# A recommendation tower on one core: five tables of 12,500 rows summed on chip in place of two, with the loads reordered and the loops unrolled

**Profiler page.** How to read it: one execution, slowest core, us unless ns; L and a number is a source line. 1 busy time by engine, 2 the same in 40 slices (tenths; PEclk the granted TensorE clock), 3 DMA queues, 4 the chain that set the end, 5 groups by cost and what they waited for, 6 DMA issues and landing times.

```text
span 252.5 us, 4210 instructions
## 1 busy us (share of the span) xinstructions
PE 165.9 (66%) x1438; PEld 145.4 (58%) x1438; DVE 151.7 (60%) x411; ACT 85.6 (34%) x165; POOL 150.4 (60%) x164
## 2 busy tenths in 40 slices
PE   0050777404003056989899899999199929997992
PEld 0020111104003045989899889999199929997992
DVE  4300140999596319989979987871668085676420
ACT  0002999970000612224234144242125113423511
POOL 4877637774677710277777778777777777720000
PEclk9999999999855555999999999999979988999999
DMA  5999633489994433211311411413111311120000
GB/s 107 238 226 231 174 135 140 150 294 229 228 306 124 135 138 131 110 53 26 29 29 26 26 26 28 26 27 22 27 28 27 22 26 26 27 16 3 0 0 0
DMA packets 10813, 22.82 MB, mean 90 GB/s; under 512 B 4753, under 2 KB 5521, under 8 KB 9545
## 3 DMA queue, kind: packets, MB, share of 16 engines
q1 hardware_dynamic: 5221, 17.14, 23.4%
q0 software_dynamic: 4864, 4.99, 13.0%
q10 hardware_dynamic: 717, 0.56, 1.0%
HBM read 22.67 MB, written 0.01 MB: 90 GB/s over the span
## 4 chain that ended last, share of the span: by engine, by line
POOL 34%; DMA 25%; issue 12%; DVE 10%; SPq 8%; PE 7%; POOLq 1%; ACT 0%; DVEq 0%
POOL grows L304 34%; DMA stage<-medium 17%; DMA rows<-gathered 7%; SPq L267 4%; PE ps L828 3%; DVE sums L481 3%; PE ps L844 2%; DMA grows<-gathered,index 2%; DVE sums L465 1%; DVE s_raw L505 1%; SPq L271 1%; SPq L269 1%; PE ps L854 1%; PE ps L815 1%; DVE sums L659 1%
## 5 line engine op out<-in xcount | busy, mean ns | idle before, releaser
L304 POOL DMA_INDIRECT grows<-gathered,index x152 | 148.6, 978 | 47.0 <-issue 43.9
L828 PE MATMUL ps<-z_hi,w_hi 128*128 128x256 f32 x192 | 58.3, 304 | 13.4 <-DVE z_lo L626 12.6
L828 PE MATMUL ps<-z_lo,w_hi 128*128 128x256 f32 x192 | 56.1, 292 | 0.0
L828 PE MATMUL ps<-z_hi,w_lo 128*128 128x256 f32 x192 | 55.9, 291 | 0.0
L828 PEld LDWEIGHTS ps<-z_hi,w_hi 128*128 128x128 f32 x192 | 38.8, 202 | 15.1 <-DVE z_lo L626 13.0
L828 PEld LDWEIGHTS ps<-z_lo,w_hi 128*128 128x128 f32 x192 | 38.9, 202 | 0.0
L828 PEld LDWEIGHTS ps<-z_hi,w_lo 128*128 128x128 f32 x192 | 38.6, 201 | 0.0
L744 PE MATMUL ps<-quot,onehot_w 92*128 (+2 forms) x32 | 17.3, 631 | 24.9 <-DMA onehot_w<-c_onehot 14.7
L770 PE MATMUL ps<-blocks,hot 128*128 128x128 bf16 (+2 forms) x384 | 25.0, 228 | 12.4 <-DVE blocks L497 12.4
L770 PEld LDWEIGHTS ps<-blocks,hot 128*128 (+5 forms) x384 | 23.4, 107 | 12.6 <-DVE blocks L497 12.6
L576 DVE COPY_PREDICATED ps<-bits,ps 128x224 f32<-128x224 int32 (+5 forms) x75 | 26.7, 356 | 0.0
(11 more groups left out here) (76 smaller groups left out, 236.3 us busy)
## 6 DMA issues: line engine op xcount, KB each, us to landing
rows<-rows_a SPq DMA_DIRECT2D x5, 1024.0 KB, 46.5
stage<-medium SPq DMA_DIRECT2D x2, 1562.5 KB
rows<-gathered SPq DMA_DIRECT2D x5, 625.0 KB
grows<-gathered,index POOLq DMA_INDIRECT x152, 3.5
rows<-rows_b SPq DMA_DIRECT2D x2, 960.0 KB, 11.5
stage<-w SPq DMA_DIRECT2D x1, 1280.0 KB
rows<-rows_b SPq DMA_DIRECT2D x1, 640.0 KB, 13.3
stage<-w SPq DMA_DIRECT2D x1, 512.0 KB
```

Source lines behind the costliest of these rows:

```text
L304: nc.gpsimd.indirect_dma_start(out=grows[:, s, t, j, :], out_offset=None, in_=gathered[j], in_offset=bass.IndirectOffsetOnAxis(ap=index[:, ...
L828: ins = nc.tensor.matmul(ps[:, B_H1 + m // 2, m % 2 * CHUNK:(m % 2 + 1) * CHUNK], w[0:n, kc, to], v[0:n, kc, :], start=kc == 0 and m % 2 = ...
```

**Starting point.**

| what | value |
|---|---|
| time, median of 3 executions | 256.06 us (255.23 to 256.95) |
| span of the profiled execution, first to last instruction | 252.5 us |
| TensorE matmul busy | 165.9 us (66%) |
| VectorE busy | 151.7 us (60%) |
| GpSimd busy | 150.4 us (60%) |
| ScalarE busy | 85.6 us (34%) |
| HBM read | 22.67 MB |
| mean granted TensorE clock | 0.916 of full speed |
| chain that ended last | GpSimd 34%, DMA 25%, issue 12%, VectorE 10% |

**Task.**

```python
e = jnp.stack([tbl_0[ids[:, 0]], ..., tbl_38[ids[:, 38]]], axis=1)    # (2048, 39, 64)
s = jnp.sum(e, axis=-1)                                               # (2048, 39)
z = s[:, _ROW] * s[:, _COL]                                           # all 741 pairs of fields
h = jnp.concatenate([z, dense_ctx], axis=1)                           # + 16 dense columns
h = jnp.maximum(h @ W_top1 + b_top1, 0.0)                             # 757 x 512
h = jnp.maximum(h @ W_top2 + b_top2, 0.0)                             # 512 x 256
y = h @ W_top3
```

**Patch.** Five medium tables are dense instead of two: the first from chunk 1 on, two from chunk 2 on, two from chunk 3 on. All eight tables of 12,500 rows start as gathered fields, so that a chunk c gathers `NGAT - dense(c)` fields per tile, with NGAT 11 where it was 10. The indirect DMA issues are 22, 20 and 16 for chunks 0 to 2 and 12 for each later chunk, 118 in all (152 before). A medium table is laid out as 98 rows on each of 128 partitions (100 on 125 before). The small tables are loaded first, then the weights, then the five medium tables in turn into two buffers, each when its buffer is free.

```diff
-MR, MQ = 100, 125
-NM = 1
+MR = 98
+DENSE_FROM = [1, 2, 2, 3, 3]
+NM = len(DENSE_FROM)
...
+            for m in range(NM):
+                if m == 0:
+                    sp.wait_ge(rows_used, NG)
+                elif m == 1:
+                    sp.wait_ge(w_lo_ready, NZ + 1)
+                else:
+                    sp.wait_ge(med_used, 2 * NP * (m - 1))
+                for i in range(2):
+                    sp.dma_start(med_in[m % 2][:, i * MH * DIM:(i + 1) * MH * DIM],
+                                 medium[m, i, :, :]).then_inc(ld_med[2 * m + i], 16)
...
+                for t in range(TPC):
+                    for j in range(dense(c), NGAT):
                         nc.gpsimd.indirect_dma_start(
```

```diff
+            def late_step(c):                                  # VectorE
+                pieces = [(m, p) for m in range(NM) if DENSE_FROM[m] == c + 1 for p in range(2 * NP)]
+                if c:
+                    hidden_rest(c - 1)
+                else:
+                    weights_rest(0)
+                    dve.wait_ge(ld_small_w, 16 * NSW)
+                for k in range(NZ):
+                    products(c, k)
+                    if c == 0:
+                        weights_rest(k + 1)
+                    else:
+                        tables_in(c, pieces[k:k + 1])
+                    products_rest(c, k)
+                tables_in(c, pieces[NZ if c else 0:])
+                pick_next(c + 1)
...
+            def pick_next(c):
+                pick_levels(c, 0, 0, 7)
+                pick_out(c, 0)
+                sum_gathered(c)
+                pick_levels(c, 1, 0, 7)
+                pick_out(c, 1)
+                cut_step_sums(c)
...
+            def late_step(c):                                  # TensorE
+                transpose_sums(c)
+                select(c, 0)
+                if c:
+                    layer2(c - 1)
+                select(c, 1)
+                layer1(c, 0)
+                if c:
+                    layer3(c - 1)
+                select(c, 2)
+                layer1(c, 1)
+                layer1(c, 2)
+                look_up(c + 1, 0)
+                look_up(c + 1, 1)
```

More of the change, by code:

```diff
@@ L49 @@
 MEDIUM = [f for f, v in enumerate(VOCABS) if v == 12500]
-MR, MQ = 100, 125
-NM = 1
+BIG = [f for f, v in enumerate(VOCABS) if v == 125000]
+MR = 98
+MH = MR // 2
 MPITCH = 128
-DENSE_MEDIUM = MEDIUM[:NM]
-GATHERED = MEDIUM[NM:] + [f for f, v in enumerate(VOCABS) if v == 125000]
+DENSE_FROM = [1, 2, 2, 3, 3]
+NM = len(DENSE_FROM)
+MCENTER = 64
+GATHERED = MEDIUM + BIG
 NGAT = len(GATHERED)
-ORDER = SMALL + DENSE_MEDIUM + GATHERED
+ORDER = SMALL + GATHERED
 NL = NS + NM
-LATE_STEPS = 4
+PIECES = ((0, 17), (17, 33), (33, 49))
+NP = len(PIECES)
 POS = {f: i for i, f in enumerate(ORDER)}
@@ L67 @@
 SLOTS = 2
-ROUNDS = CHUNKS // SLOTS
-RING = 4
+RING = 3
 KC = (NPAIR + NDENSE + P - 1) // P
@@ L73, with mhot_at, dense, tower @@
 PARTS = 3
-QK = 64 + NS
+QT = 64
+QK = QT + NL
 SK = PARTS * NF
 ROUND = 12582912.0
[L77 to L85, removed]
-NPART = MASK_B + FPG_B
-def tower(nc, ids_sample, ids_gather, ids_field, rows_a, rows_b, medium, gathered, dense_t, w1, w2, b2, w3,
+SMALL_AT = NM * MR
+NCOL = SMALL_AT + NG * R
+DVE_HOT = 6
+BIAS_A, BIAS_B, BIAS_M, MASK_A = 0, 1, 2, 3
+MASK_B = MASK_A + FPG_A
+NPART = MASK_B + FPG_B
+MHOT_AT = [0]
+for start in DENSE_FROM:
+    MHOT_AT.append(MHOT_AT[-1] + BATCH - start * CHUNK)
+def mhot_at(m, sample):
+    return MHOT_AT[m] + sample - DENSE_FROM[m] * CHUNK
+def dense(c):
+    return sum(start <= c for start in DENSE_FROM)
+MBLOCKS = []
+for m, start in enumerate(DENSE_FROM):
+    at = start * CHUNK
+    while at < BATCH:
+        to = min(BATCH, (at // 512 + 1) * 512)
+        MBLOCKS.append((m, at, to))
+        at = to
+def tower(nc, ids_sample, ids_gather, ids_field, rows_a, rows_b, medium, gathered, dense_t, ones_t, w1, w2, b2, w3,
           c_field, c_part, c_pow2, c_onehot, c_select, c_ident, y_out):
@@ L120, in tower @@
         sums = sb("sums", [P, NCOL], fp32)
-        rest = sb("rest", [P, NCOL], fp32)
+        rest = sb("rest", [P, NG * R], fp32)
         sum_parts = sb("sum_parts", [P, PARTS, NCOL], bf16)
         blocks = sb("blocks", [P, PARTS, NG, P], bf16)
[L125 to L136, removed]
+        hot = sb("hot", [P, NG, BATCH], bf16)
+        mhot = sb("mhot", [P, MHOT_AT[NM]], bf16)
+        mquot = sb("mquot", [P, 2, TILES, NM], fp32)
+        mlow = sb("mlow", [P, TILES, NM], i32)
+        bits = sb("bits", [P, TILES // 2, NS, 5], i32)
+        mbits = sb("mbits", [P, TILES, NM, 7], i32)
         grows = sb("grows", [P, SLOTS, TPC, NGAT, DIM], fp32)
@@ L206, in tower @@
         picked = sem("picked")
-        index_ready = sem("index_ready")
         gathered_in = [sem(f"gathered_in{s}") for s in range(SLOTS)]
-        grows_used = [sem(f"grows_used{s}") for s in range(SLOTS)]
+        grows_used = sem("grows_used")
         cut_step = sem("cut_step")
@@ L271, in _ @@
             sp.dma_start(w3_s[:, :], w3).then_inc(ld_small_w, 16)
[L273 to L281, removed]
@@ L288, in _, with gather @@
+            for c in range(CHUNKS):
+                sp.wait_ge(y_copied, c + 1)
+                sp.dma_start(y_out[c, :, :], y_s[:, :]).then_inc(y_stored, 16)
+            sp.wait_ge(y_stored, 16 * CHUNKS)
         @block.gpsimd
         def _(pool):
-            pool.wait_ge(ld_ids_g[0], 16)
-            def gather(it, s, j0):
-                if s > 0:
+            def gather(c):
+                if c == 0:
+                    pool.wait_ge(ld_ids_g[0], 16)
+                if c == 1:
                     pool.wait_ge(ld_ids_g[1], 16)
[L297 to L301, removed]
+                if c >= SLOTS:
+                    pool.wait_ge(grows_used, c - SLOTS + 1)
@@ L302, in gather @@
                 for t in range(TPC):
-                    for j in range(j0, NGAT):
+                    for j in range(dense(c), NGAT):
                         nc.gpsimd.indirect_dma_start(
[L305 to L315, removed]
+                            out=grows[:, c % SLOTS, t, j, :], out_offset=None, in_=gathered[j],
+                            in_offset=bass.IndirectOffsetOnAxis(
+                                ap=ids_g[:, c * TPC + t, j:j + 1].bitcast(u32), axis=0),
+                        ).then_inc(gathered_in[c % SLOTS], 16)
@@ L427, in step @@
                 round_products(c, 2)
-            with nc.scalar.Fori(1, CHUNKS - 1) as c:
-                step(c, False)
-            step(CHUNKS - 1, True)
+            for c in range(1, CHUNKS):
+                step(c, c == CHUNKS - 1)
             hidden1(CHUNKS - 1)
@@ new lines, in _, with hot_small @@
+            nc.vector.scalar_tensor_tensor(out=quot[QT:QK, :], in0=quot[0:NL, :], scalar=1.0, in1=quot[0:NL, :],
+                                           op0=ALU.add, op1=ALU.mult).then_inc(quot_ready, 1)
+            def hot_small(b, g):
+                q, n, first, used = GROUPS[g]
+                bias = part_c[0:used, BIAS_A:BIAS_A + 1] if g < NGA else part_c[0:used, BIAS_B:BIAS_B + 1]
+                dve.wait_ge(bcast_ready, b * NG + g + 1)
+                nc.vector.tensor_scalar(hot[0:used, g, b * 512:(b + 1) * 512], ps[0:used, g, :], bias, 0.0,
+                                        ALU.add, ALU.max).then_inc(dhot_ready, 1)
@@ L478, in sum_group, with small_bits @@
+            def small_bits(half):
+                n = TILES // 2
+                nc.vector.tensor_tensor(
+                    bits[:, :, :, :],
+                    ids_s[:, half * n:(half + 1) * n, 0:NS].unsqueeze(3).broadcast_to([P, n, NS, 5]),
+                    pow2[:, 0:5].unsqueeze(1).unsqueeze(1).broadcast_to([P, n, NS, 5]),
+                    ALU.bitwise_and).then_inc(bits_ready, 1)
             def sum_group(g):
@@ L480, in sum_group, with cut_columns, cut_groups @@
                 dve.wait_ge(ld_rows[g], 16)
-                nc.vector.tensor_reduce(sums[0:used, NM * MR + g * R:NM * MR + (g + 1) * R],
+                nc.vector.tensor_reduce(sums[0:used, SMALL_AT + g * R:SMALL_AT + (g + 1) * R],
                                         rows[0:used, g % RING, :].rearrange("p (r d) -> p r d", d=DIM), AX.X,
                                         ALU.add).then_inc(rows_used, 1)
-            def cut_sums(g0, g1, lo, kinds):
-                hi = NM * MR + g1 * R
+            def cut_columns(lo, hi):
+                left = rest[:, 0:hi - lo]
                 link(nc.vector.tensor_copy(sum_parts[:, 0, lo:hi], sums[:, lo:hi]))
-                link(nc.vector.tensor_tensor(rest[:, lo:hi], sums[:, lo:hi], sum_parts[:, 0, lo:hi], ALU.subtract))
-                link(nc.vector.tensor_copy(sum_parts[:, 1, lo:hi], rest[:, lo:hi]))
-                link(nc.vector.tensor_tensor(sum_parts[:, 2, lo:hi], rest[:, lo:hi], sum_parts[:, 1, lo:hi],
-                                             ALU.subtract))
```

(222 more changed lines are left out.)

290 lines of the change are left out of this document (103 added, 187 removed).

**Estimate beforehand.** Sums and waits in a row were to set three early steps, TensorE the four later: first cut 56 us, plus 107, then four of 18.5 to 237, plus 23.6, span 261, time 264 us, range 246 to 280.

**After the run.** The edit cost 2.8% of the run time.

The kernel after the change takes 263.55 us (median, 262.48 to 264.0), against 256.5 us before in the same measurement: a ratio of 1.0283, with a 95% interval of 1.0217 to 1.0349. It is 2.8% slower. The profiled execution has a span of 262.2 us (252.5 before).

A forecast was written before the change was run, and what follows sets the result against it.

The forecast's parts named there:

- gathers would no longer bound: GpSimd over the whole kernel: 34 gathers, 42 us, are taken away, so that it no longer sets the pace.
- TensorE would bound four later steps of 18.5 us: Last four steps, after chunk 3's cut at 163 us: TensorE, 22 of 24 us busy, bounds them, to 237 us.
- gathers keep all cuts of before 20.8 us apart: Kernel before: 152 gathers of about 1.25 us each keep the eight cuts 20.8 us apart on average.
- the first cut would come at 56 us: Start of the kernel: with small tables loaded first, the first cut comes at 56 us, 27 earlier.
- the tables' sums come onto the path: First three steps: a table costs VectorE 7.0 us, and the next chunk's lookup waits until its tables are summed.
- the three steps take 33, 37 and 37 us: First three steps: VectorE's 19, 26 and 26 us, 11 us of waits in each, plus weights in the first.
- TensorE's clock: First three steps: partly at the half clock that a thinly used TensorE had at 84 to 96 us before.
- table sums could fill the waits and the time be 241 us: Strongest other side: first cut 50 us, steps 28, 32 and 32, span 238, time 241 us; chance of faster 0.27.
- the end: Stretch behind the last cut: 23.6 us, as in the kernel before.

**Why the prediction was right.**

It forecast 264 us, slower, and 263.55 us was measured. The main cause of the outcome is that three steps near the start, which took 62.4 us before, took 115.0. A step is the time from the cut of one chunk's sums (the last of the VectorE operations that split them into three bf16 parts) to the cut of the next chunk's. In these steps VectorE sums five tables of 6.97 us, and the next chunk's lookup and pick wait for those sums, behind the layers of the chunk before. With the sums and their cuts left out, the three steps took 82.6 us; with the interleaved order of the later steps as well, 61.1 us. So 32.4 us of the 115.0 are sums and their cuts and 21.5 us are order, and what is left is about what the steps took before. Against that stand the gains, 31.4 us at the start and 12.0 us in the four later steps, and the balance of the spans is +9.7 us.

Step by step:

- *That gathers would no longer bound, and TensorE would bound four later steps of 18.5 us.* Right. In the last four steps the cuts came 17.8 us apart in place of 20.8, with TensorE busy 70.90 of 71.20 us and GpSimd waiting for buffers. No row gives the 18.5 us (22 of 24 us busy at a spacing of 20.8 us would be 19.1). The premise, that gathers keep all cuts of before 20.8 us apart, was right for a part of them only: 20.8 us is the average of steps of 26.7, 18.4, 17.4, 17.2, 22.9, 23.4 and 19.7 us. VectorE waited for gathered rows only behind the fourth cut, 14.4 us in all; there a chunk has 18 gathers, 22.5 us at about 1.25 us each.
- *That the first cut would come at 56 us.* It came at 51.7 (83.1 before). The first medium table is off the start. The last links before the cut were the ScalarE one-hots of the medium tables, until 43.3 us, 4.3 us of lookups, and the picks. The loads were quicker than before: a transfer of 1,568 KB on 128 partitions landed in a median of 8.6 and 11.5 us, where the two of 1,562.5 KB on 125 partitions held VectorE up for 32.3 us in all. The Trainium skill's page "DMA: Bandwidth & Descriptors", section "Why a DMA increments its semaphore by 16 and not by 1", says that a transfer is spread over the largest number of engines up to 16 that divides the slowest dimension of both its sides, which is 5 for 125 partitions and 16 for 128. These times agree in direction; the order of the loads changed as well, and no run here parts the two, nor the other changes that shortened the start.
- *That the tables' sums come onto the path.* Right, and shown by leaving them out: 32.4 us gone out of 115.0, while VectorE's work fell by 39.0.
- *That the three steps take 33, 37 and 37 us.* They took 33.8, 39.9 and 41.3. This term was 8 us short. In the second and third VectorE had 28.1 and 28.2 us to do where 26 had been reckoned (the cuts of each table's sums, about 1 us, were left out), and stood idle 11.8 and 13.1 us where 11 was estimated. In the first, 24.0 us of work and 9.8 us idle came near 33 by luck. Part of it is TensorE's clock, as the prediction had said: in the second step, behind 9.48 us in which it stood still, TensorE was granted 0.50, the lower of its levels of 1.2 and 2.4 GHz. With extra matmuls that kept it busy in those waits, the three steps took 103.1 us and the kernel 250.41 us.
- *That table sums could fill the waits and the time be 241 us.* That did not happen in the kernel as changed. With each table used one chunk later and the lookups interleaved from the start, the kernel took 237.69 us, but even then the sums were hardly hidden: the three steps took 89.9 us, 28.8 more than with the same order and no sums. VectorE was busy 28 of 33 us, and TensorE waited up to 5.5 us for operands that stood behind sums in VectorE's queue. The Trainium skill's page "PSUM — Partial Sum Buffer", section "Engine vs sequencer instructions", calls VectorE's queue strictly first in, first out; this trace agrees, with five reductions of 5.78 us in one row between two levels of a pick, and TensorE idle 4.28 us for what comes of that pick.

So the sum came out at 261 us of span against 262.2 measured partly because misses cancelled: the start 4.3 us and the later steps 2.8 us better than forecast, the three steps 8.0 us worse, the end 0.7 us worse (the rows would have given 23.8 us for the end, not 23.6). That the time came so close is luck in that respect; the direction and the mechanism are not.

**What to carry to other kernels.**

Work that is moved off a bounding engine onto another is free only where it neither fills that engine nor stands between two stages that used to overlap. Here 34 gathers fewer, about 42 us at 1.25 us each, were paid with 39 us of VectorE work at the one place where VectorE and TensorE had to take turns. Before tables are summed on chip, look at the steps in which the sums must be made, not at the average load: VectorE was busy 69% of the span, and yet 32.4 us of its 39 us of sums lengthened it. An order that puts a lookup behind all layers of the chunk before costs even with nothing to sum, 21.5 us in three steps here.

The kernel before shows the other case: it spread the second of its two tables thinly. Two pieces of 1.48 us stood in each of the steps of 18.4 and 17.4 us, and the next step, with none, took 17.2 us. That suggests that sums in small pieces cost little; no run here tried it with five tables.

**What the runs showed of the hardware that was not expected.**

Extra work on TensorE made the kernel faster. 124 matmuls of 512 columns, 32.3 us of busy time, in the waits of three steps took the granted clock there from 0.65 to 0.75 up to 0.83 to 0.95 and the time from 263.55 to 250.41 us, that is, from 2.8% slower than the kernel before to 2.8% faster (each against the kernel before in its own measurement). Without sums to wait for, 60 such matmuls brought 6.5 us (232.56 to 226.09, one time each).
